# Projection by f32r halves, and positions added by VectorE, in the token stages of a two-block transformer kernel

### Which function is being tuned?

```python
x = x + attn_a(layernorm(x), w_qkv, w_proj, b_proj)   # windows: 32 to either side, 16 heads of 16
x = x + ffn(layernorm(x), CB, SCB, bias)              # x @ CB.T * SCB / 127 + bias
x = x + attn_b(layernorm(x), Wq, Wk, Wv, Wo)          # causal; q and k get positions added, per head
x = x + ffn(layernorm(x), CB, SCB, bias)
# x: 4 x 2048 x 256, float32
# attn_a: qkv = x @ w_qkv, softmax(q k^T * 16 ** -0.5, in the window) @ v, then @ w_proj + b_proj
# attn_b: q = x @ Wq + pos, k = x @ Wk + pos, v = x @ Wv, scale 256 ** -0.5, then @ Wo
```

### Which lines change?

The projection's input (already multiplied by the inverse sums) is split into f32r halves by ScalarE (upper, a copy) and VectorE (lower, a subtraction), and its weights are split in the setup; the projection is then written as the ffn is. This puts a step "split_a" into the pipeline, one slot longer. Positions are loaded as 128 rows and added by VectorE from the bank into R; the three parts are then made from R. A bank of q or k comes free after this addition, not after the subtraction. The window attention's mask is kept once per tile, its buffer of partial maxima is smaller, and LOWS, a ring of 12-row buffers in both attentions, has 3 places for 4.

```diff
-LOWS = 4
+LOWS = 3
...
-        splits = [("qkv_a", full["qkv_a"], 0), ("ffn", turned, None), ("qkv_b", full["qkv_b"], 2)]
+        splits = [("qkv_a", full["qkv_a"], 0), ("ffn", turned, None), ("qkv_b", full["qkv_b"], 2),
+                  ("proj_a", full["proj_a"], 2), ("proj_b", full["proj_b"], 2)]
...
-           (True, True): dict(scale_a=0, project=1, stat_f=1, rstd_f=1, norm_f=1, turn_f=2, ffn=3, stat_q=3, rstd_q=4,
-                              norm_q=4, turn_q=5, qkv_0=6, qkv_1=6),
-           (True, False): dict(scale_a=0, project=1, stat_f=1, rstd_f=1, norm_f=2, turn_f=3, ffn=4),
+           (True, True): dict(scale_a=0, split_a=1, project=2, stat_f=2, rstd_f=2, norm_f=2, turn_f=3, ffn=4, stat_q=4,
+                              rstd_q=5, norm_q=5, turn_q=6, qkv_0=7, qkv_1=7),
+           (True, False): dict(scale_a=0, split_a=1, project=2, stat_f=2, rstd_f=2, norm_f=3, turn_f=4, ffn=5),
...
+            at_parts = m.sb("at_parts", [P, 2, 2, KC, GW], F32R)
+            at_upper, at_lower = m.sem("at_upper"), m.sem("at_lower")
...
+                    if g == 2 and pos:
+                        sp.dma_start(pos_sb[:], con["pos_d"].unsqueeze(0).broadcast_to([P // D, D, S])).then_inc(pos_in, 16)
...
-                        sp.wait_ge(y_done, y_place["project", g - 1] + 2)
+                        sp.wait_ge(at_lower, g)
...
-                for stage, g in slots(["project", "stat_f", "turn_f", "ffn", "turn_q", "qkv_0", "qkv_1", "stat_q"] if w_proj is not None else
+                for stage, g in slots(["project", "stat_f", "split_a", "turn_f", "ffn", "turn_q", "qkv_0", "qkv_1", "stat_q"] if w_proj is not None else
...
+                    if stage == "split_a":
+                        dve.wait_ge(at_upper, g + 1)
+                        dve.tensor_tensor(at_parts[:, g % 2, LOWER], at[:, g % A_RING], at_parts[:, g % 2, UPPER],
+                                          ALU.subtract).then_inc(at_lower, 1)
...
                     if stage in ("qkv_0", "qkv_1"):
+                        if pos and not n_qk:
+                            dve.wait_ge(pos_in, 16)
+                        if pos:
+                            for n in (n_qk, n_qk + 1):
+                                dve.wait_ge(qk_done, n + 1)
+                                if n >= RING:
+                                    dve.wait_ge(mid_done, n - RING + 1)
+                                    dve.wait_ge(low_done, n - RING + 1)
+                                dve.tensor_tensor(R[:, n % RING, :], qk_bank[n % QKB][:],
+                                                  pos_sb[:, g % QG * GW:(g % QG + 1) * GW], ALU.add).then_inc(summed, 1)
                         for i in range(2):
                             dve.wait_ge(hi_done, n_qk + 1)
-                            if pos and not n_qk:
-                                dve.wait_ge(pos_set, 2)
-                            if n_qk >= RING:
+                            if n_qk >= RING and not pos:
                                 dve.wait_ge(mid_done, n_qk - RING + 1)
                                 dve.wait_ge(low_done, n_qk - RING + 1)
-                            dve.tensor_tensor(R[:, n_qk % RING, :], qk_bank[n_qk % QKB][:], parts[:, n_qk % RING, 0, :],
-                                              ALU.subtract).then_inc(rest_done, 1)
+                            dve.tensor_tensor(R[:, n_qk % RING, :], R[:, n_qk % RING, :] if pos else qk_bank[n_qk % QKB][:],
+                                              parts[:, n_qk % RING, 0, :], ALU.subtract).then_inc(rest_done, 1)
                             n_qk += 1
...
-                for stage, g in slots(["turn_f", "norm_q", "turn_q", "qkv_0", "qkv_1", "norm_f"] if w_proj is not None else
+                for stage, g in slots(["split_a", "turn_f", "norm_q", "turn_q", "qkv_0", "qkv_1", "norm_f"] if w_proj is not None else
                                       ["qkv_0", "turn_q", "qkv_1", "norm_q"]):
+                    if stage == "split_a":
+                        act.wait_ge(scaled, g + 1)
+                        if g >= 2:
+                            act.wait_ge(y_done, y_place["project", g - 2] + 2)
+                        act.activation(at_parts[:, g % 2, UPPER], at[:, g % A_RING], ACT.Copy).then_inc(at_upper, 1)
...
-                            act.wait_ge(qk_done, n + 1)
+                            act.wait_ge(summed if pos else qk_done, n + 1)
                             if n >= RING:
                                 act.wait_ge(parts_out[n % RING], 16 * (n // RING))
-                            act.activation(parts[:, n % RING, 0, :], qk_bank[n % QKB][:], ACT.Copy).then_inc(hi_done, 1)
+                            act.activation(parts[:, n % RING, 0, :], R[:, n % RING, :] if pos else qk_bank[n % QKB][:],
+                                           ACT.Copy).then_inc(hi_done, 1)
...
-                            pe.wait_ge(scaled, g + 1)
+                            pe.wait_ge(at_lower, g + 1)
...
-                                if stage == "project":
-                                    for c in range(KC):
-                                        last = pe.matmul(bank, at[:, g % A_RING, c, rows], w[w_proj][:, c, :],
-                                                         start=(c == 0 and not bias), stop=(c == KC - 1))
-                                else:
-                                    for p, (c, x_half, w_half) in enumerate(PRODUCTS):
-                                        last = pe.matmul(bank, xT["f"][:, g % 2, x_half, c, rows], w["ffn"][:, w_half, c, :],
-                                                         start=(p == 0 and not bias), stop=(p == len(PRODUCTS) - 1))
+                                left, right = (at_parts, w[w_proj]) if stage == "project" else (xT["f"], w["ffn"])
+                                for p, (c, x_half, w_half) in enumerate(PRODUCTS):
+                                    last = pe.matmul(bank, left[:, g % 2, x_half, c, rows], right[:, w_half, c, :],
+                                                     start=(p == 0 and not bias), stop=(p == len(PRODUCTS) - 1))
                             last.then_inc(y_done, 1)
...
-                                pe.wait_ge(rest_done, n_qk - QKB + 1)
-                            if pos:
-                                pe.matmul(qk_bank[n_qk % QKB][:], spread[:], pos_sb[:, g % QG * GW:(g % QG + 1) * GW],
-                                          start=True, stop=False)
+                                pe.wait_ge(summed if pos else rest_done, n_qk - QKB + 1)
                             for p, (c, x_half, w_half) in enumerate(PRODUCTS):
                                 last = pe.matmul(qk_bank[n_qk % QKB][:], w[w_qkv][:, w_half, c, i * P:(i + 1) * P],
-                                                 xT["q"][:, g % 2, x_half, c, :], start=(p == 0 and not pos),
+                                                 xT["q"][:, g % 2, x_half, c, :], start=(p == 0),
...
-        part = m.sb("part", [P, HG, QT, QG])
+        part = m.sb("part", [P, HG, QT, 1 if windows else QG])
...
-            mask_q = m.sb("mask_q", [P, 3, 2 * KW])
+            mask_q = m.sb("mask_q", [P, 3, KW])
```

More of the change, by code:

```diff
@@ L70, in constants @@
     first, last = mid & (kk >= WIN), mid & (kk < P + WIN)
-    win_q = np.stack([np.concatenate([first, mid], 1), np.concatenate([mid, mid], 1),
-                      np.concatenate([mid, last], 1)], 1)
+    win_q = np.stack([first, mid, last], 1)
     win_q = np.where(win_q, 0.0, NEG).astype(f)
@@ L89, in constants @@
     pos_d = np.ascontiguousarray(pos.T)
-    upper = (pos_d.view(np.uint32) & np.uint32(0xFFFFF000)).view(f)
-    pos_t = np.concatenate([upper, pos_d - upper], 0)
-    spread = np.tile(np.eye(D, dtype=f), (2, P // D))
     return {"ident": ident, "causal_kq": causal_kq, "causal_q": causal_q,
             "win_q": np.ascontiguousarray(win_q.reshape(P, -1)), "win_k": np.ascontiguousarray(win_k.reshape(P, -1)),
-            "pos_t": pos_t, "own_top": own_top.reshape(TOPS, HG, -1).view(f), "spread": np.ascontiguousarray(spread)}
+            "pos_d": pos_d, "own_top": own_top.reshape(TOPS, HG, -1).view(f)}
 class Memory:
@@ L133, in setup_phase @@
         full = {n: m.sb(f"full_{n}", [P, KC, 3 * C]) for n in ("qkv_a", "qkv_b")}
+        full.update({n: m.sb(f"full_{n}", [P, KC, C]) for n in ("proj_a", "proj_b")})
         full_bias, halves, picked = m.sb("full_bias", [2, 2, C]), m.sb("halves", [2, 2, 2, C], F32R), m.sb("picked", [2, 2, 2, C])
@@ L145, in setup_phase @@
                  [(cb[:], rows(dram["CB"])), (scb[:], dram["SCB"].rearrange("(k p) -> p k", p=P))],
-                 [(w["proj_a"][:], rows(dram["w_proj"])),
+                 [(full["proj_a"][:], rows(dram["w_proj"])),
                   (full["qkv_b"][:, :, 0:C], rows(dram["Wq"])), (full["qkv_b"][:, :, C:2 * C], rows(dram["Wk"])),
-                  (full["qkv_b"][:, :, 2 * C:3 * C], rows(dram["Wv"])), (w["proj_b"][:], rows(dram["Wo"])),
```

(23 more changed lines are left out.)

### What did one profiled run look like?

How to read it: one execution, slowest core, us unless ns; L and a number is a source line. 1 busy time by engine, 2 the same in 40 slices (tenths; PEclk the granted TensorE clock), 3 DMA queues, 4 the chain that set the end, 5 groups by cost and what they waited for, 6 DMA issues and landing times. The chain is left out here.

```text
span 2833.8 us, 61491 instructions
## 1 busy us (share of the span) xinstructions
PE 2611.1 (92%) x22724; PEld 1365.5 (48%) x22788; DVE 2116.2 (75%) x6709; ACT 1746.4 (62%) x2377; POOL 718.8 (25%) x1201
## 2 busy tenths in 40 slices
PE   6967888869999699999999999999999999999688
PEld 5855666648998333333333333333333333333278
DVE  5546788746664498888888888888888888888056
ACT  5953555535666257767766766766766766776533
POOL 3744454435553201101111110110110110110143
PEclk9977999989999689999999999999999999999899
DMA  7779888847754842022032022022112102000384
GB/s 234 255 227 220 212 199 201 216 105 222 234 186 151 202 103 50 5 54 50 5 86 51 5 54 54 14 73 54 29 27 54 43 12 54 6 5 10 83 257 142
DMA packets 207915, 300.85 MB, mean 106 GB/s; under 512 B 26844, under 2 KB 161280, under 8 KB 207584
## 3 DMA queue, kind: packets, MB, share of 16 engines
q1 hardware_dynamic: 205408, 292.92, 38.7%
q10 hardware_dynamic: 2208, 4.00, 0.6%
HBM read 192.76 MB, written 104.09 MB: 105 GB/s over the span
## 5 line engine op out<-in xcount | busy, mean ns | idle before, releaser
L977 ACT ACTIVATE causal_probs<-causal_s_bank 128x1024 f32<-128x1024 f32 (+3 forms) x1280 | 1087.1, 893 | 459.3 <-PE causal_s_bank L887 311.2
L1038 DVE TENSOR_REDUCE causal_part<-causal_m_bank 128x1 f32<-128x512 f32 x1536 | 977.8, 685 | 129.1 <-PE causal_m_bank L939 122.2
L939 PE MATMUL causal_m_bank<-causal_KA,causal_QA 96*128 96x512 bf16 (+3 forms) x2560 | 777.5, 356 | 26.9 <-DMA causal_QA<-q_parts 18.3
L887 PE MATMUL causal_s_bank<-causal_QA,causal_KA 108*128 108x512 bf16 (+3 forms) x2560 | 706.6, 348 | 2.2 <-ACT causal_probs L977 1.7
L916 PE MATMUL causal_o_bank<-causal_probs,causal_V 128*17 128x512 f32 (+3 forms) x5120 | 591.8, 534 | 0.4 <-ACT causal_probs L977 0.4
L1034 DVE CUSTOM_DVE_ANT_0 causal_junk<-causal_m_bank,causal_mask_q 128x128 bf16<-128x128 f32 (+3 forms) x1024 | 446.3, 486 | 112.9 <-PE causal_m_bank L939 95.2
L939 PEld LDWEIGHTS causal_m_bank<-causal_KA,causal_QA 96*128 96x128 bf16 x2560 | 204.5, 97 | 646.9 <-DVE causal_part L1038 309.7
L1025 DVE CUSTOM_DVE_ANT_0 window_junk<-window_m_bank,window_mask_q 128x192 bf16<-128x192 f32 x1024 | 294.0, 353 | 66.5 <-PE window_m_bank L935 51.2
L887 PEld LDWEIGHTS causal_s_bank<-causal_QA,causal_KA 108*128 108x128 bf16 x2560 | 242.3, 98 | 193.5 <-ACT causal_probs L977 24.0
L1075 POOL TENSOR_SCALAR causal_neg<-causal_top 128x16 f32<-128x16 f32 x64 | 17.1, 267 | 1235.2 <-DVE causal_top L1045 1235.2
L891 PE MATMUL causal_s_bank<-causal_mask_k,ident_b 128*128 128x128 bf16 x1024 | 204.1, 220 | 0.0
(11 more groups left out here) (155 smaller groups left out, 3075.1 us busy)
## 6 DMA issues: line engine op xcount, KB each, us to landing
window_QA<-q_parts SPq DMA_DIRECT2D x90, 256.0 KB, 5.8
window_KA<-k_parts SPq DMA_DIRECT2D x90, 256.0 KB, 6.9
causal_QA<-q_parts SPq DMA_DIRECT2D x90, 256.0 KB, 5.7
causal_KA<-k_parts SPq DMA_DIRECT2D x90, 256.0 KB, 5.6
window_V<-values SPq DMA_DIRECT2D x32, 544.0 KB, 8.8
q_parts<-first_parts SPq DMA_DIRECT2D x32, 384.0 KB, 2.9
k_parts<-first_parts SPq DMA_DIRECT2D x32, 384.0 KB, 2.8
q_parts<-middle_parts SPq DMA_DIRECT2D x32, 384.0 KB, 2.8
```

The source lines that it names most:

```text
L887: last = pe.matmul(bank[:, off:GW], KA[0:ROWS + TOPS, buf, j, PAD + kb * P:PAD + (kb + 1) * P], QA[0:ROWS + TOPS, buf, j, PAD + g * GW + o ...
L939: last = pe.matmul(bank[:, h * n:(h + 1) * n], q_tile(t, j + h), KA[0:ROWS, buf, j + h, PAD + c * GW:PAD + c * GW + n], start=True, stop=True)
L977: act.activation(probs[:, n_pv % 2, 2 * half:2 * half + 2, off:GW], s_bank[:, n_half % 2, :, off:GW], ACT.Exp, scale=score_scale).then_inc ...
L1038: ins = dve.tensor_reduce(part[:, j, t, c:c + 1], bank[:, 0:n], AX, ALU.max)
```

### What were the times without the change?

| what | value |
|---|---|
| median of three runs | 2838.79 us |
| the profiled execution | 2835.61 us |
| its span in the trace | 2833.8 us |
| TensorE busy | 2611.1 us (92%) |
| VectorE busy | 2116.2 us (75%) |
| ScalarE busy | 1746.4 us (62%) |
| GpSimd busy | 718.8 us (25%) |
| DMA | 300.85 MB, mean 106 GB/s |

### Did it help?

New time over old: 1.0144, so slower.

The kernel after the change takes 2881.74 us (median of four runs, 2870.19 to 2884.19); beside it the kernel before took 2840.68 us. The ratio is 1.0144, with a 95% interval of 1.0121 to 1.0168: some 41 us slower, where 19 us faster was forecast.

The account below looks back on a forecast made before the run. TensorE was taken to bound the middle token stage. Minus 18 us there and minus 2 us in the last stage, with setup growth of 1 to 2 us about paid for by the smaller mask, made minus 19: 2,820 us, range 2,802 to 2,840.

Parts of the forecast that it names:

- The 36 us that TensorE was to save in the middle stage: Middle stage: three quarters of 48 us, from dropping the position products (27.0 us) and the cheaper projection (21 us).
- VectorE's room: Middle stage: VectorE has some 190 of 320 us busy, gains 44 and 22 us; 255 us remain below the shortened stage.
- minus 18 us: Middle stage: half of TensorE's 36 us counted, since paired banks let neither engine run far ahead.
- A split was to cost at most 1.4 us: Middle stage, VectorE: each of 16 splits of 1,024 columns priced at twice the subtraction's row, 22 us in all.
- The last stage was to save 2 us: Last stage: products save at most 12 us, but transfers at its start and added splits leave minus 2 us.
- The strongest way to the other side: Middle stage: VectorE's 61.9 us of waits stay, half of 66 us added, projection's gain lost: about 2,865 us; slower 0.15.

### Why was the prediction wrong?

**The main cause.** The kernel lost 41 us mainly to the way in which the projection was split, not to the positions: with the projection's change alone it took 2865.36 us, 1.0096 times the time before (1.0075 to 1.0118); with the positions' change alone 2843.55 us, 1.0001 times (0.9979 to 1.0023). Together they cost some 13 us more than one by one (by ratios that leave 11 us either way); the traces show 7 us of that in the middle stage, which then fills in 101.1 us and not in 94.5, with a slot of 19.76 us and not 19.48. Of the 40.5 us that the two token stages lost, 26 lie in their fillings (from a stage's first load to the sixth group's turn_f) and 14 behind them. The split brought two costs. In steady state VectorE's half of it stands ahead of VectorE's subtraction for turn_f (the step that turns the ffn's input, through the same two banks as turn_q, that of qkv); TensorE waits for that subtraction 1.78 us a slot, and 0.80 us for the norm, more than the 1.14 us a slot that the change takes off TensorE (18.33 to 17.19 us), and a slot of the middle stage goes from 18.33 to 19.76 us. With this one step moved behind turn_q in VectorE's order, nothing taken out, a slot took 17.80 us. While the middle stage fills, TensorE waits 46.2 us and not 29.4: for the split of groups that have just arrived, and for the norm, which the longer pipeline puts behind the arrival of a later group. The early load of the positions adds to this filling, by 5.3 us with the positions' change alone.

**The 36 us that TensorE was to save in the middle stage were half of that.** I took the rows of TensorE's groups, which overlap in time, and counted three quarters. The slots measure it without overlap: a slot was 18.33 us of solid TensorE work before, and has 17.19 us of it after, so 1.14 us times 16 groups, 18 us. Each half was over-priced: with the positions' change alone a slot held 17.56 us of TensorE work, 12 us less over 16 groups, where three quarters of the row are 20; with the projection's alone 17.90 us, 7 us less, where they are 16. The 385 us of rows that the forecast set against 293 us of busy time also hold 15 us of the causal stage's products, and reach 20 us further. The busy time of one slot in a stretch where an engine never pauses is the better row for such a sum.

**VectorE's room was the wrong question; this is the step that failed.** The prediction saw that VectorE, filled to 255 us, still fitted into the shorter stage, and counted half of TensorE's saving, minus 18 us; the middle stage took 27 us more. That treats VectorE's new work as volume. Its volume did fit: VectorE was busy for 17.07 of 19.76 us, and the same work in another order, 15.73 us of it, ran in slots of 17.80 us. What counted was which step TensorE waits for and what stands ahead of it in VectorE's fixed order. The order of the steps and the banks that each step frees were in the code, ahead of the result.

**A split was to cost at most 1.4 us, and cost 2.57.** The split reads both operands from SBUF and runs beside GpSimd's scaling (the product of the next group's input with the inverse sums), which does as well. Alone it took 1.23 us: so it did in the same place when GpSimd's scaling was moved away, and TensorE's wait fell from 1.78 to 0.43 us, the slot from 19.76 to 18.41 us. So the forecast held for a split alone; and even then the slot was no shorter than the 18.33 us of before. Beside the scaling it took 2.57 us and ended 1.08 us behind it, as if it had waited for it to end. The Trainium skill, "SBUF — State Buffer", section "Who interferes with whom", says that a VectorE instruction with two SBUF inputs contends with a GpSimd instruction that reads SBUF, and calls the shared port an exclusive lock; its section "Summary: rules for kernel authors" says that the second to issue is blocked until the first ends. The traces agree: 2.57 us with the scaling 0.93 us ahead, 1.82 us with it 1.66 us ahead, 1.23 us without it. In all 56 cases, in five kernels, in which a split started during a scaling it ended 1.08 or 1.09 us behind it.

**The last stage was to save 2 us, and lost 13.** It went from 168.9 to 182.3 us, 9.8 us of the loss in its filling (77.2 to 87.0 us). With the split in the place that the change gave it the stage took 179.9 to 182.3 us in four kernels, with the split first in VectorE's order 177.4 and 177.8, and with the old projection 168.9 to 172.7 in four. In the changed kernel the split stands between VectorE's statistics and its additions for the ffn, as its timeline shows:

```profile
2828.63 1.23 DVE L415 TENSOR_TENSOR last_at_parts<-last_at,last_at_parts 128x1024 fp32r<-128x1024 f32 x1
...
2829.77 1.28 DVE L437 TENSOR_TENSOR last_xT_f<-last_t_bank,last_xT_f 128x512 fp32r<-128x512 f32 x2
...
2830.97 1.28 DVE L412 TENSOR_TENSOR last_X<-last_y_bank,last_X 128x512 f32<-128x512 f32 x2
...
2831.80 3.06 PE L583 MATMUL last_y_bank<-proj_b,last_at_parts 128*128 128x256 f32 x24 [1.62 <-DVE last_X L412]
```

TensorE waits 1.62 us for the first of these additions (0.49 us before), and its slot goes from 8.34 to 8.80 us in the mean though its work fell. The rest lies in the filling: from the start of the fifth group's scaling to the fourth group's turn_f it took 15.7 to 16.1 us in the four traces without the split and 20.2 to 21.9 in the six with it. Lengthening the pipeline alone did not do that here (16.1 us, and 170.7 us for the stage). The timeline of the changed kernel shows why, around the arrival of the fifth group:

```profile
2752.22 2.39 POOL L467 TENSOR_TENSOR last_at<-last_at,last_inv 128x1024 f32<-128x1024 f32 x1 [13.06 <-DMA last_at<-attn_out]
...
2754.64 1.06 ACT L505 ACTIVATE last_at_parts<-last_at 128x1024 fp32r<-128x1024 f32 x1 [10.61 <-POOL last_at L467]
...
2755.80 1.23 DVE L415 TENSOR_TENSOR last_at_parts<-last_at,last_at_parts 128x1024 fp32r<-128x1024 f32 x1 [3.32 <-ACT last_at_parts L505]
...
2758.97 5.42 PE L583 MATMUL last_y_bank<-proj_b,last_at_parts 128*128 128x256 f32 x24 [4.51 <-DVE last_X L412]
```

The fifth group arrives late. ScalarE and VectorE wait for it with their halves of the split, and their steps for earlier groups, which are ready, stand behind; so VectorE's addition, for which TensorE waits 4.51 us, comes only after the split. TensorE goes on 6.7 us behind the start of this scaling, and 2.4 us behind it with the longer pipeline alone. With the split first in VectorE's order the addition stood behind it too: the move that shortened the slot (to 8.40 us) left the filling at 86.6 us.

**The filling was missing from the sum.** In the middle stage it went from 84.7 to 101.1 us. The sum priced it at nothing. Three parts were measured by themselves. With the new projection alone, longer pipeline included, it took 94.5 us. With the longer pipeline alone it took 92.8 us: GpSimd's step for one group then stands behind the scaling of a group that has yet to arrive. With the positions on VectorE and their one megabyte loaded early it took 90.0 us; the same kernel with this load behind the ninth group took 78.2 us, and 2828.34 us in all, 0.9973 times the time before (0.9954 to 0.9993). Loaded behind the eighth group, the positions only held the fifth group instead of the fourth. So the half of the change that cost nothing by itself had won 11 us in the middle stage and lost them to its own load. The new projection's 9.8 us (of which the longer pipeline alone makes 8.1) and the positions' 5.3 us come to 15 of the 16 us; that they add up like this when together follows from these runs by themselves and was not taken apart further.

**The strongest way to the other side**, at 2,865 us, came nearest, 17 us short, and for the wrong reason. It had VectorE wait for ScalarE's first part with the added work on top. That wait, 61.9 us before, is down to 0.3 us after, and the additions alone gave slots of 17.78 us.

**What stays open.** With the split later in both engines' orders, the split first in the last stage and the positions behind the eighth group, slots were 17.80 and 8.40 us, and the kernel still took 1.0081 times the time before; its middle stage filled in 100.9 us, with 35.0 us of TensorE's waits for the split (21.4 of them for the first group) and 11.1 for the norm. How much of this the longer pipeline makes, how much the load, which there still held the fifth group, and how much the split itself, is not shown: a kernel with the split later and the load behind the ninth group, or with the new projection and the old lags, was not tried.

### What carries over to other kernels?

Where engines run fixed orders and hand banks to one another, ask of a new step which later step of the same engine another engine waits for, and put the new one behind it: one word moved in a list was worth 2 us a slot here. Then look at what else runs at that moment: VectorE's split, which reads two operands from SBUF, took twice its time here beside GpSimd's scaling. Cost the filling by itself, since it was the larger part of the loss here: what is loaded there, and behind whose arrival each engine's next step stands.

### What did the runs show of the hardware that was not expected?

A blocked VectorE operation shows no idle time: the split's own duration grows, from 1.23 to 2.57 us and, where it starts 0.57 us behind the scaling and not 0.93, to 2.91 us, and so VectorE looks busier than it is. It goes the other way as well. A small operation of GpSimd in the last stage, on 4 columns, starts 0.05 us behind the split and takes 1.26 us, where it takes 0.24 us otherwise; on the timeline of the changed kernel:

```profile
2828.68 1.26 POOL L474 TENSOR_SCALAR last_var_f<-last_mv_f 128x4 f32<-128x4 f32 x1 [3.56 <-DVE last_mv_f L431]
```

The same operation in a kernel that has the split first in that stage, away from it:

```profile
2791.14 0.24 POOL L475 TENSOR_SCALAR last_var_f<-last_mv_f 128x4 f32<-128x4 f32 x1 [4.22 <-DVE last_mv_f L432]
```

The mean of a group in the list of lines hides this: it is 2,055 ns for the split, and no split that runs undisturbed takes that (1.16 to 1.23 us in all 55 of them).
